# Context tiles, softmax totals and a residual add at other places of a windowed attention

## The diff under test

- Context tiles: behind scoring steps 0 to 3 of groups 0 and 3 and steps 0 and 3 of group 1, and behind value steps 0 and 7 of the value blocks of groups 0, 1 and 2 (they run in groups 1, 2 and 3). Before: one behind each of the 16 scoring steps. The last one's store moves from value step 0 of group 2 to value step 0 of group 3.
- The totals of group 0 stand behind scoring step 1 of group 1 on TensorE, and the division by them behind scoring step 3 of group 1 on VectorE.
- The residual add of a group's fourth tile stands behind value step 0 instead of ahead of it.
- At the start the conditions of the first four tiles have buffers of their own and are all loaded at once, the gates are loaded ahead of three input tiles, the first square root and normalisation stand ahead of the wait for weights and gates, the normalisation of the next tile stands between a tile's staging operations, and the tanh of the gates stands behind the staging of the first four tiles.

```diff
@@ -186,7 +186,7 @@
         o_ps = [stack.enter_context(nc.psum_tensor(f"o0_ps{s}", [P, 2, DIM], F32)) for s in range(2)]
         w_ps = [stack.enter_context(nc.psum_tensor(f"w0_ps{s}", [P, DIM], F32)) for s in range(2)]
 
-        w_in, x_in, cond_in = sem("w_in"), [sem(f"x_in{k}") for k in range(7)], [sem("cond_in0"), sem("cond_in1")]
+        w_in, x_in, cond_in = sem("w_in"), [sem(f"x_in{k}") for k in range(7)], [sem(f"cond_in{k}") for k in range(4)]
         aux_in, kv_w_in, ct_in = sem("aux_in"), sem("kv_w_in"), [sem("ct_in0"), sem("ct_in1")]
         kv_done, kv_copied, kv_stored = sem("kv_done"), sem("kv_copied"), [sem("kv_stored0"), sem("kv_stored1")]
         pads, tanh_done = sem("pads"), sem("tanh_done")
@@ -209,8 +209,8 @@
             b = a[..., start:start + length]
             return bass.AP(b.tensor, b.offset, [list(b.ap[0]), [1, n], [1, length]])
 
-        kv_after_scores = {(g, wq): 1 for g in range(GROUPS) for wq in range(WINDOW // WQ)}
-        kv_after_values = {}
+        kv_after_scores = {(g, wq): 1 for g, steps in enumerate(((0, 1, 2, 3), (0, 3), (), (0, 1, 2, 3))) for wq in steps}
+        kv_after_values = {(g, d): 1 for g in range(GROUPS - 1) for d in (0, HD - 1)}
 
         def kv_tiles(g, step, after):
 
@@ -242,6 +242,10 @@
         def bank(use):
 
             return w_ps[at[use] % 2][:, :] if use in at else o_ps[use[1] % 2][:, 0, :]
+
+        def cond_of(k):
+
+            return o_sb[:, k, :] if 2 <= k < GT else cond[:, k % 2, :]
 
         def back_of(n):
 
@@ -324,10 +328,10 @@
             load_x(0, 1, 0)
             sp.dma_start(w_sb[:], w_qkvo).then_inc(w_in, 16)
             sp.dma_start(b_sb[:], b_qkvo).then_inc(w_in, 16)
+            sp.dma_start(tg[:], gates).then_inc(w_in, 16)
             load_x(2, 3, 2)
             load_x(1, 2, 1)
             load_x(3, 4, 3)
-            sp.dma_start(tg[:], gates).then_inc(w_in, 16)
             sp.dma_start(sel[:], sel_in).then_inc(aux_in, 16)
             for part in range(1, 4):
                 load_x(4 * part, 4 * part + 4, part + 3)
@@ -432,20 +436,15 @@
         def _(act):
             def load_cond(k):
 
-                if k >= 2:
-                    act.wait_ge(qkv_done, 3 * (k - 1))
+                if k >= GT:
+                    act.wait_ge(qkv_done, 3 * (k - 3) if k < GT + 2 else 3 * (k - 1))
                 n = order[k] if k < GT else k
-                act.dma_start(cond[:, k % 2, :], ctx[n]).then_inc(cond_in[k % 2], 16)
-
-            load_cond(0)
-            load_cond(1)
+                act.dma_start(cond_of(k), ctx[n]).then_inc(cond_in[k % 4], 16)
+
+            for k in range(GT):
+                load_cond(k)
             for n in range(2):
                 act.dma_start(ct[:, n, :, :], ctx_t[n]).then_inc(ct_in[n], 16)
-            act.wait_ge(w_in, 48)
-            nc.scalar.activation(tg[:, :], tg[:, :], ACT.Tanh).then_inc(tanh_done, 1)
-            act.wait_ge(tanh_done, 1)
-            nc.scalar.activation(gated_bo[:], b_sb[:, 3:4], ACT.Copy, scale=tg[:, 0:1]).then_inc(tanh_done, 1)
-
             def deviation(k):
                 act.wait_ge(var_ready, k + 1)
                 a, b = batches[k]
@@ -470,10 +469,16 @@
                     act.wait_ge(qkv_done, 3 * k + j + 1)
                     if j == 0 and g >= 2:
                         act.wait_ge(multiplied, first_score[g - 2] + 16)
+                    if j == 2 and k == 0:
+                        deviation(1)
+                    if j == 2 and k + 1 < GT:
+                        normalised(order[k + 1], k + 1)
                     if j == 2 and k >= 2:
                         act.wait_ge(v_kept[k % 2], 16 * (k // 2))
                     nc.scalar.activation(dst, bank(("qkv"[j], n)), ACT.Identity, bias=b_sb[:, j:j + 1]).then_inc(staged, 1)
-                if k + 2 < TILES:
+                if k < 2:
+                    load_cond(k + GT)
+                elif GT <= k < TILES - 2:
                     load_cond(k + 2)
 
             def store_kv(n):
@@ -495,12 +500,13 @@
                     store_kv(n - 1)
 
             deviation(0)
-            deviation(1)
             normalised(order[0], 0)
+            act.wait_ge(w_in, 48)
             for k, n in enumerate(order):
-                if k + 1 < GT:
-                    normalised(order[k + 1], k + 1)
                 stage_tile(n, k)
+            nc.scalar.activation(tg[:, :], tg[:, :], ACT.Tanh).then_inc(tanh_done, 1)
+            act.wait_ge(tanh_done, 1)
+            nc.scalar.activation(gated_bo[:], b_sb[:, 3:4], ACT.Copy, scale=tg[:, 0:1]).then_inc(tanh_done, 1)
             act.wait_ge(tanh_done, 2)
             deviation(2)
             mine = Own(act, act_own)
@@ -595,8 +601,6 @@
 
             def before(d):
 
-                if d == 0:
-                    store_kv(TILES - 1)
                 if d in (2, 4):
                     tile_moments(GT + 1 + d // 2)
                 if d == 7:
@@ -605,6 +609,7 @@
             def beside(d):
 
                 if d == 0:
+                    store_kv(TILES - 1)
                     for i in range(2):
                         first_inputs(0, i)
                 if d == 1:
@@ -696,8 +701,8 @@
 
             def project_tile(n, k):
                 pe.wait_ge(xn_ready, k + 1)
-                pe.wait_ge(cond_in[k % 2], 16 * (k // 2) + 16)
-                for j, rhs in enumerate((xn[:, k % 2, :], cond[:, k % 2, :], cond[:, k % 2, :])):
+                pe.wait_ge(cond_in[k % 4], 16 * (k // 4) + 16)
+                for j, rhs in enumerate((xn[:, k % 2, :], cond_of(k), cond_of(k))):
                     ps = take(("qkv"[j], n))
                     nc.tensor.matmul(ps[:, :], w_sb[:, j, :], rhs, start=True, stop=True).then_inc(qkv_done, 1)
 
@@ -919,9 +924,9 @@
                         project_out(n)
                     for n in kv_tiles(g, wq, "s"):
                         context_kv(n)
-                if g == 0:
-                    totals(0)
-                else:
+                    if (g, wq) == (1, 1):
+                        totals(0)
+                if g >= 1:
                     for d in range(HD):
                         if d < 2 and g >= 2:
                             pe.wait_ge(added, GT * (g - 2) + 3 + d)
@@ -1045,7 +1050,7 @@
                         variance(3)
                     if g == 0 and wq == 1:
                         deviation(3)
-                    if g == 1 and wq == 0:
+                    if g == 1 and wq == 3:
                         softmax_after(0)
                     if g >= 2 and wq >= 1:
                         add(GT * (g - 2) + wq - 1)
@@ -1055,11 +1060,11 @@
                     if wq == 3:
                         dve.wait_ge(s_out, 4 * g + 3)
                         own.done(nc.vector.tensor_tensor(tree[:, 0:4, :], tree[:, 0:4, :], sc[:, 8:12, :], ALU.max))
-                if g >= 2:
-                    add(GT * (g - 2) + 3)
                 if g >= 1:
                     own.wait()
                     values(g - 1, 0)
+                if g >= 2:
+                    add(GT * (g - 2) + 3)
                 softmax_before(g)
                 if g >= 1:
                     for d in range(1, HD):
```

## What the kernel has to compute

```python
x = x + tanh(g_xattn[0]) * window_attention(layernorm(x), ctx, Wq, bq, Wk, bk, Wv, bv, Wo, bo)
x = x + tanh(g_ffn[0])   * lora_experts(layernorm(x), route_w, A, Bw)
x = x + tanh(g_xattn[1]) * latent_attention(layernorm(x), ctx, Wq1, Wk1, Wv1, Wo1)
x = x + tanh(g_ffn[1])   * routed_ffn(layernorm(x), ...)

def window_attention(x, cond, ...):
    q, k, v = Wq @ x + bq, Wk @ cond + bk, Wv @ cond + bv      # per example, (64, 512)
    dots = einsum('bhdt,bhdtw->bhtw', q, windows(pad(k))) * scale
    out  = einsum('bhtw,bhdtw->bhdt', softmax(dots), windows(pad(v)))
    return Wo @ out + bo

def latent_attention(latents, context, ...):
    hidden = concatenate([context, latents])                   # keys and values of both
    ...
```

## Baseline

| what | measured |
| --- | --- |
| time, median of three (lowest to highest) | 1375.3 us (1371.61 to 1375.34) |
| the profiled execution: its time, its span | 1370.76 us, 1368.9 us |
| TensorE matmul, VectorE, ScalarE busy in the span | 92%, 54%, 36% |
| stretch of the attention's products on VectorE | 19.8 to 440 us |
| one product of VectorE (scoring and value steps alike) | 2285 ns, 128 in all |
| VectorE's subtraction of the peak, and its division by the totals, per group | 4.4 us each, with 1.8 us for the reciprocal |
| VectorE's idle time ahead of scoring products in this stretch | 18.3 us, of it 13.0 us for TensorE's scores |
| TensorE per step: scores, projection of a tile, projection out | 3.64, 3.03, 1.88 us |
| TensorE, totals of group 0; of a later group | 9.91 us; 21.5 us for three |

### Profiler output for the unedited kernel

One profiled execution on the slowest core, in us unless ns is written; L12 is line 12 of the kernel. 1 busy time (PEld: TensorE's weight loads), 2 busy tenths in 40 slices (PEclk: granted clock), 3 DMA queues, 4 the chain that ended last, 5 costly groups with the idle time before them and its releaser, 6 DMA issues. The chain is left out here.

```text
span 1368.9 us, 20912 instructions
## 1 busy us (share of the span) xinstructions
PE 1263.1 (92%) x7801; PEld 810.0 (59%) x7802; DVE 734.0 (54%) x1202; ACT 498.6 (36%) x1365; POOL 94.3 (7%) x104
## 2 busy tenths in 40 slices
PE   5989979879869899999999999999999898999997
PEld 1444644545546677666667767676654344777743
DVE  5968996898987335343433444343344384222237
ACT  4434314312322245434353535344342310444420
POOL 0000000000000000000000000000000001566510
PEclk9999999999999999999999999999999999999999
DMA  7412134035240520000000000000000852445555
GB/s 273 106 54 88 52 83 110 28 64 126 88 95 2 108 103 1 12 13 12 12 13 13 1 24 1 24 1 23 1 1 1 316 229 92 154 166 164 169 216 206
DMA packets 51189, 111.14 MB, mean 81 GB/s; under 512 B 6048, under 2 KB 26912, under 8 KB 49696
## 3 DMA queue, kind: packets, MB, share of 16 engines
q1 hardware_dynamic: 28000, 57.52, 14.0%
q10 hardware_dynamic: 15424, 27.27, 5.8%
q0 software_dynamic: 7680, 25.17, 5.5%
HBM read 69.96 MB, written 31.59 MB: 74 GB/s over the span
## 5 line engine op out<-in xcount | busy, mean ns | idle before, releaser
L1145 DVE TENSOR_REDUCE m_in<-o_ps 128x2 f32<-128x256 f32 x128 | 54.2, 423 | 271.3 <-PE o_ps L871 271.0
L854 PE MATMUL s_ps<-m_o,m_s 128*128 128x512 f32 x384 | 174.3, 593 | 1.9 <-DVE m_s L1140 1.9
L842 PE MATMUL s_ps<-m_qk 128*128 128x256 f32 x768 | 174.1, 380 | 0.2
L573 ACT ACTIVATE m_in<-o_ps,m_in 128x128 f32<-128x128 f32 x256 | 91.8, 363 | 185.6 <-DVE m_in L1145 184.9
L842 PEld LDWEIGHTS s_ps<-m_qk 128*128 128x128 f32 x768 | 142.5, 190 | 20.8 <-issue 2.1
L997 DVE TENSOR_TENSOR m_prod<-m_qk 128x2048 f32<-128x2048 f32 x64 | 142.3, 2285 | 18.3 <-PE s_ps L734 13.0
L1011 DVE TENSOR_TENSOR m_prod<-m_s,m_v 128x2048 f32<-128x2048 f32 x64 | 142.3, 2285 | 12.6 <-PE o_ps L751 8.4
L751 PE MATMUL o_ps<-m_prod,ident 64*64 64x256 f32 x2048 | 123.4, 396 | 20.1 <-issue 11.0
L751 PEld LDWEIGHTS o_ps<-m_prod,ident 64*64 64x64 f32 x2048 | 80.8, 140 | 61.9 <-issue 20.2
L854 PEld LDWEIGHTS s_ps<-m_o,m_s 128*128 128x128 f32 x384 | 68.5, 190 | 67.9 <-issue 65.0
L871 PEld LDWEIGHTS o_ps<-m_s,m_prod 96*128 96x128 f32 x512 | 73.3, 191 | 35.0 <-issue 31.3
(11 more groups left out here) (262 smaller groups left out, 1833.5 us busy)
## 6 DMA issues: line engine op xcount, KB each, us to landing
wr<-in_w_routed ACTq DMA_DIRECT2D x4, 3072.0 KB, 21.8
wr<-z_rows SPq DMA_DIRECT2D x8, 1024.0 KB, 12.0
m_o<-m_o SPq DMA_DIRECT2D x20, 256.0 KB, 5.8
m_v<-padded SPq DMA_DIRECT2D x8, 544.0 KB, 6.9
padded<-m_in SPq DMA_DIRECT2D x16, 264.0 KB, 2.8
m_in<-in_ctx ACTq DMA_DIRECT2D x16, 256.0 KB, 2.9
m_in<-in_ctx_t ACTq DMA_DIRECT2D x16, 256.0 KB, 2.7
out<-X SPq DMA_DIRECT2D x8, 512.0 KB, 3.5
```

The costliest lines, as they stand in the source:

```text
L573: nc.scalar.activation(probs[:, u % 3, g2, :], sc_ps[u % 2][:, g2 * P:(g2 + 1) * P], ACT.Exp, bias=npeak[:, u % 3, g2:g2 + 1], accum_out=s ...
L842: last = nc.tensor.matmul(ps[:, j * 2 * P:(j + 1) * 2 * P], wq_sb[:, c, k * P:(k + 1) * P], ht[:, n % 2, c, :], start=(c == 0), stop=(c == ...
L854: last = nc.tensor.matmul(ps[:, :], ot[:, t % 2 * HC + k // G, k % G, :], wo_sb[:, k, :], start=(k == 0), stop=(k == HC * G - 1))
L1145: V.tensor_reduce(npeak[:, u % 3, :], sc_ps[u % 2][:, 0:2 * P].rearrange("p (g s) -> p g s", g=2), AX_X, ALU.max, negate=True).then_inc(pe ...
```

## On the chip

Change in run time: -1.7%.

The changed kernel takes 1350.0 us (median of four runs, 1349.36 to 1350.72) against 1373.45 us (1370.46 to 1375.34): a ratio of 0.9827, 95% interval 0.981 to 0.9844. That is 23.4 us less, where 29 us less was forecast.

A forecast was written before the change was run, and what follows sets the result against it. VectorE was taken to hold the stage from its first product to about 390 us, each removed idle microsecond reaching the end. 6.5 (start) + 4.5 (totals) + 15 (group 2) + 3 (add) = 29 us; 1375.3 - 29, about 1347 us, range 1340 to 1358.

The forecast's parts named there:

- The edges are free: Value block edges: six moved tiles stand beside VectorE's softmax passes (6 to 7 us each), where TensorE idles, so cost nothing.
- Group 2 gains 15 of 17.7 us: Group 2: without context tiles TensorE needs about 8.6 us a step against VectorE's 9.6; 15 of 17.7 us waits go.
- The add is worth 3 us, in group 3: Group 3, which keeps its four tiles: the add behind the first value step hides most of a 3.71 us wait, 3 us.
- The totals, with two tiles fewer, are worth 4.5 us in group 1: Group 1: the 7.94 us totals wait and old 2.27 and 1.85 us waits go, two new 3 to 4 us waits come; net 4.5 us.
- The start is worth 6.5 us: Start: with root and normalisation ahead of the gates, first projection starts near 8 us instead of 15.6; 6.5 us taken.
- about 7 us: Totals of group 0 between group 1's scoring steps: they cost TensorE about 7 us where it already carries two context tiles.

## Looking back

### Why the prediction was right, with the gain put 6 us too high

**The main cause** is the move of six context tiles from scoring steps to the edges of the value blocks. In the changed kernel with the tiles alone put back the time was 1370.2 us instead of 1350.0 us; the old kernel with the tiles alone moved took 1361.5 us instead of 1373.6 us. A tile is 5.6 us of TensorE. In a scoring step of group 2 TensorE needs about 8.2 us without it and 13.5 us with it, and VectorE at most 10.7 us (four products, a residual add and a step of the search for the peak); as VectorE can be only four products ahead, it stood for the difference (2.88 us in such a step of the kernel before). The Trainium skill ("Perfetto Trace Analysis", Optimization Strategy) says that where the most contended engine changes over time, interleaving the regimes can help. The traces agree: TensorE had 92% busy time in the span before and 94% after, but the gain came from taking work out of the steps where it was the slower engine and putting it where VectorE was.

**The edges are free**: right, nearly. The prediction held that a tile beside VectorE's softmax passes costs nothing. The value stretch of group 1, with two such edges, took 39.3 us after and 39.4 us before. In the changed kernel a backlog came through only in the last group, whose four scoring steps kept their tiles: the value steps that run there went from 41.8 to 43.1 us. An edge is free only while TensorE reaches it in time. With the totals at their old place the value steps of group 0 took 41.4 us instead of 39.3 us, both with the tiles alone moved and with the totals alone put back: TensorE ended the first edge's tile 6.9 us after VectorE had begun the next products. In the changed kernel VectorE's division by the totals (6.1 us) stands in front, and the tile ended 0.8 us after that point.

**Group 2 gains 15 of 17.7 us**: it gained 16.4 us, but for two reasons, where the prediction gave the whole to the tiles. This was luck in part. With the add alone put back, that group took 58.8 us instead of 52.9 us and VectorE stood 6.65 us ahead of the add. With the tiles alone moved, it still stood 6.58 us there, and the group gained 11.2 of its 16.4 us. The old wait of 10.48 us was only in part TensorE's backlog; the other part was the chain from the last scores over a tile's projection to the fourth projection out, and a value step in front of the add now fills it.

**The add is worth 3 us, in group 3**: right for that group, where putting the add back brought a wait of 3.72 us. The group as a whole gained 2.0 us in the changed kernel's profile, because its first scores ran at a lower granted clock there (0.57), and 3.6 us in two kernels with the same order where they ran at 1.00. But the add as a whole was undersized: with it alone put back the kernel took 1357.4 us, 7.4 us more than the changed kernel, as group 2 lost 5.9 us with it too.

**The totals, with two tiles fewer, are worth 4.5 us in group 1**: that group gained 5.2 us, and the two new waits came as forecast, 3.34 and 3.47 us for a forecast of 3 to 4 us. Most of it belongs to the tiles: with them alone moved the group gained 3.8 us. With the totals alone put back group 1 lost only 1.1 us, the value steps behind it 2.1 us more, and the whole kernel took 1348.9 us (1347.9 to 1351.8), no slower. What the new place saved of the 7.94 us wait was given back in two waits, since the sums themselves are still 7.1 us of TensorE.

**The start is worth 6.5 us**: this is the step that failed. The first product did come 6.8 us earlier, and group 1 began 0.6 us later than before. The prediction took the lead of the first product for a lead of the stage and looked only at what delays the first tile. The third tile's values had to wait for a buffer whose store, issued among the loads of the start, took 10.1 us instead of at most 4.9 us. With two more buffers for values group 1 began 3.7 us earlier and the kernel took 1346.8 us. The other 3.7 us of the 7.4 us lost are read from the traces, and no run took their causes out. The next tile's normalisation stands between a tile's staging operations on ScalarE, and the tiles follow at 3.7 to 3.9 us instead of 2.8 to 3.2 us. The tanh now stands behind the first square roots, the table of the square root is loaded again behind it, and this load of 1.28 us stands between a variance and its square root.

The Trainium skill ("Perfetto Trace Analysis", Optimization Strategy) says that the same gap repeating on an engine can mean too little room for the next tile, by the count of buffers; here the gap came only once, and two more buffers did remove it. The Trainium skill ("ScalarE: Activation LUTs", What ACT_TABLE_LOAD costs) gives 1283 ns for a load and about 1380 ns for a drain with it; the trace agrees with the first, 1.28 us, and shows no drain, as the load of the tanh's table started 0.02 us after the operation in front of it (29.14 + 0.69 to 29.85 us) and the tanh 0.02 us after the load (29.85 + 1.28 to 31.15 us).

**Sum**: 29 us forecast (1375.3 - 29 is 1346.3 us, put as about 1347), 23.4 us measured. In the two profiles, which differ by 20.5 us, the start came to 0.6 us lost where 6.5 us were forecast, and this is the largest error. The other three terms came to 23.6 us (5.2, 16.4 and 2.0 us) for 22.5 us forecast, and the last value block and the last stretch gave back 2.4 us, of which the last stretch's 1.1 us is within its spread of 5 us.

Open: why the early store was slow. It was read from its time alone: the last load that the same engine issued at the start landed at about 23.9 us, 0.8 us ahead of the store, and before the change at about 21.1 us, when the first store had only just been issued (20.66 us). A store on another queue was not tried, nor the old start with the rest of the change.

### What to carry to other kernels

Where two engines feed each other through a few slots, add up each engine's work step by step and not over the stage: filler work belongs in the steps where the engine that carries it is the faster one, here beside the softmax passes, and a consumer that waits on the end of a chain belongs behind work that is ready. An earlier first result is a gain only if every later tile of the pipeline keeps the lead, so follow the second, third and fourth tile through their buffers and stores before it is counted. Parts of such a change do not add up (here 12.1 us for the tiles alone, 3.4 us for all the rest alone, 23.4 us together), so an attribution needs a run with each part taken out.

### What was not expected of the hardware

TensorE's matmuls ran at a lower clock behind some of its idle stretches. Granted clock (the number behind the engines' busy times) of two stretches that hold the same sums of group 0, first the kernel before, where TensorE had just been idle for 6.6 us:

```profile
88.10:98.10 10.00, 9.94 (x36) 8.03 (x40) 2.06 (x1) 1.33 (x3) 0.00 (x0) 0.72 0.01 2
```

then the changed kernel, where they follow other matmuls at once:

```profile
107.40:114.40 7.00, 7.00 (x33) 5.89 (x31) 5.58 (x4) 2.00 (x3) 0.00 (x0) 1.00 0.27 76
```

The sums took 9.91 us at a mean of 0.72, partly at the lower level of 1.2 GHz, and 7.07 us at 1.00, the level of 2.4 GHz. So closing this gap also shortened the sums by 2.8 us, and the "about 7 us" that the prediction gave them at their new place came out. TensorE's busy time over the whole span did not fall (1263.1 us before, 1264.5 us after).

The clock behind a gap was not the same each time. The first scores of group 1 come behind 4.3 us of idle time of TensorE, first in the changed kernel, then in the one with more value buffers:

```profile
86.45 3.28 PE L739 MATMUL s_ps<-m_prod,sel_sb 128*32 128x512 f32 x16 [4.26 <-DVE m_prod L1002]
90.85 1.92 PE L739 MATMUL s_ps<-m_prod,sel_sb 128*32 128x512 f32 x16 [1.13 <-DVE m_prod L1002]
```

```profile
82.76 3.07 PE L744 MATMUL s_ps<-m_prod,sel_sb 128*32 128x512 f32 x16 [4.25 <-DVE m_prod L1007]
87.16 3.42 PE L744 MATMUL s_ps<-m_prod,sel_sb 128*32 128x512 f32 x16 [1.34 <-DVE m_prod L1007]
```

The same 16 matmuls took 1.92 us at a granted clock of 1.00 and up to 3.64 us at 0.50 (both halves, with the tiles put back). VectorE's next wait was 3.34, 4.84 and 5.16 us in these three kernels, so differences of 1.5 to 2 us between single waits of two profiles can be the clock and not the change. What decides how long the clock stays low behind such a gap is not shown here: behind 2.27 us of idle time at the end of group 2's scoring it was 1.00 in the changed kernel and 0.61 with the add put back.

The other surprise was the store of 264 KB at the start: 9.7 to 10.1 us in all five kernels with the new start, and at most 4.9 us for such stores in the first 60 us of the two with the old one.
